# A four-layer graph network on one core: encoder one-hots in pairs and counts stored from ScalarE's queue, attention scores spread by TensorE, result stored window by window

## The chip, the cores and the metric

The kernel runs on one core of a Trainium2 chip. The metric is the device time of one execution in microseconds (us), lower is better. Engine names: PE is TensorE, ACT is ScalarE, DVE is VectorE, POOL is GpSimd, and SP is SyncE, which only issues DMAs here; DMAs can also be issued from ACT's and POOL's instruction streams.

## The reference, cut to what matters

```python
# N = 3125 nodes, E = 50000 edges (sorted by dst), 128 features
h = relu(layernorm(x)); x = x + gcn_twice(h, edges, L0)          # "l0"
h = relu(layernorm(x)); x = x + message_net(h, edge_attr, L1)    # encoder + 3 message layers, "l1"
h = relu(layernorm(x)); x = x + hyper_attention(h, src, dst, W)  # "attend"
h = relu(layernorm(x)); x = x + gcn_twice(h, edges, L3)          # "l3"
return x

# the edge encoder of l1, one row for each edge:
e = layernorm(gelu(edge_attr @ w_edge + b_edge))

# hyper_attention, src is the node and dst the hyperedge of each incidence:
scores = sum(h[src] * W, axis=-1)
w = exp(scores - segment_max(scores, dst)[dst])
out = segment_sum(w / segment_sum(w, dst)[dst] * h[src], dst)
```

## The kernel before, in words

The 3125 nodes are cut into W = 25 windows of R = 125. The sparse graph is turned into a dense matrix of edge counts, `a_rows` in device memory: for each window of receivers, 25 blocks of 128 x 125 bf16 counts. With it, each graph sum is a chain of 25 products.

Most stages are written with `pipeline(engine, count, [(lead, f), ...])`: in step c the engine runs f for item c + lead, for each f in the order listed, and waits with semaphores. The first and last steps are unrolled, the rest is a hardware loop of four steps a turn. An engine does its own list strictly in order.

**The encoder stage** (`encode_and_count`, L783) has 100 steps, four for each window. A step handles 500 edges and a quarter of a window's counts (6, 6, 6 or 8 classes of 125 nodes):

- SP's list is L832, load `raw` (500 rows of 512 bytes, laid on 125 partitions) for step c + 4; L843, store the counts of step c - 1; L837, store `edges` (128 partitions x 2 x 2000 bytes) of step c - 4. A load waits until PE has transposed the tile that used its buffer (`turned`).
- PE's list is L862, transpose `raw` of c + 1; L880, two products of one row that add the bias, once its low part and once its high part; L883, the edge product; L892, transpose the result of c - 3 back; L871, the counting products of step c, of two one-hot tiles in bf16. L871 waits for `taken`, since `ps_c` is one buffer.
- ACT's list is L905, copy of the transposed input of c + 1; L918, gelu; L924, the high part of the encoded edges of c - 4; L911, the counts from PSUM to `a_sb`, with their sums.
- DVE makes the two one-hots (L949), the statistics (L956, L964, L970), the normalised rows (L980) and the low part (L989). POOL takes the root (L936).

A one-hot tile is laid out as [128 edges, 128 places, 8 classes], so the product of class k reads every eighth element.

**The attention stage** (`attend`, L1877): DVE computes the 3125 scores as `s_col`, 125 x 25 (L1925, L1926). PE transposes them (L1985), DVE copies them, SP stores them to device memory (L1909) and loads them back, repeated on 125 partitions, as `srel` (L1911). Then each window needs, on DVE, `member` (L1938), the masked maximum (L1942), its negative (L1945), the weighted sum (L1950), and for an earlier window the bound (L1956), the reciprocal (L1959) and the addition to x (L1962). ACT takes the exponent (L1971) and copies (L1979) what PE transposes (L1995) for its 25 products (L2006).

**The last spread** (`spread`, L1139, called by `gcn`): 25 windows of 25 products (L1234), with `at` loaded on SP (L1255) four windows ahead. After it, `store_result` (L2059) stores x as one DMA in a block of its own (L2066).

Of the kernel before, what the change touches and what calls it, by code (L numbers as in the profile page):

```python
# [23 lines left out]
R = 125  # L24
# [758 lines left out]
def encode_and_count(nc, ctx, K, attr, attr_by_window, w_edge, b_edge, edges, cells, a_dram):  # L783
# [6 lines left out]
    with Part(nc, "encode", ctx) as p:  # L790
        wt, bias = p.sb("wt", [D, D]), p.sb("bias", [1, B, D])
        bias_h, bias_l, ones = p.sb("bias_h", [1, B * D], F32R), p.sb("bias_l", [1, B * D], F32R), p.sb("ones", [1, TILE], F32R)
# [10 lines left out]
        oh_s, oh_r = ([p.sb(f"{n}{b}", [128, 128, 8], BF16) for b in two] for n in ("oh_s", "oh_r"))  # L803
# [8 lines left out]
        begun, chain, bias_split, cell_in, hot, counted, taken = (  # L812
            p.sem(n) for n in ("begun", "chain", "bias_split", "cell_in", "hot", "counted", "taken"))
# [9 lines left out]
        def _(sp):  # L823
            sp.dma_start(cell[:, :, :].rearrange("p w c -> p (w c)"), cells[0, :, :]).then_inc(cell_in, 16)
            sp.dma_start(wt[:, :], w_edge).then_inc(consts, 16)
            for b in range(B):
                sp.dma_start(bias[:, b, :], b_edge.rearrange("(a n) -> a n", a=1)).then_inc(consts, 16)
# [12 lines left out]
            def store_counts(c, m, n):  # L840
                at_least(sp, taken, c + 1)
                width = min(COUNT[m] * R, NP - FIRST[m] * R)
                sp.dma_start(a_dram[bass.ds(n.value, 1), :, FIRST[m] * R:FIRST[m] * R + width].rearrange("a p n -> p (a n)"),  # L843
                             a_sb[m][:, 0:width]).then_inc(a_out[m], 16)

            unsorted = sp.value_load(K.unsorted[0:1, 0:1], min_val=0, max_val=E)
            with sp.If(unsorted > 0):
                pipeline(sp, STEPS, [(4, loads(attr_by_window)), (-1, store_counts), (-4, store)])
            with sp.Else():
                pipeline(sp, STEPS, [(4, loads(attr)), (-1, store_counts), (-4, store)])  # L850
# [5 lines left out]
        def _(pe):  # L856
# [8 lines left out]
            def count(c, m, n):  # L865
# [29 lines left out]
            pe.wait_ge(consts, 16 * (B + 1))  # L895
            pe.wait_ge(bias_split, 3)
# [3 lines left out]
        def _(act):  # L900
# [24 lines left out]
            pipeline(act, STEPS, [(1, copy_in), (0, gelu), (-4, copy_high), (0, take_counts)])  # L925
# [14 lines left out]
        def _(dve):  # L940
            def one_hots(k):
                def f(c, m, n):
# [48 lines left out]
            dve.wait_ge(consts, 16 * (B + 1))  # L991
            nc.vector.tensor_copy(ones[:, :], K.ones[0:1, 0:TILE]).then_inc(bias_split, 1)
            nc.vector.tensor_copy(bias_h[:, :], flat).then_inc(bias_split, 1)
            dve.wait_ge(bias_split, 2)
# [1173 lines left out]
```

## Time and profile before

| | us |
|---|---|
| median of 3 executions | 3603.8 |
| lowest and highest | 3601.85 and 3607.64 |
| the profiled execution | 3606.25 |
| span of its instructions | 3604.4 |
| encoder stage (first load issued to the next stage's first work) | 297.9 to 762.6 |
| attention stage (scores to the next stage) | 3083.8 to about 3350 |
| last spread and store | 3498 to 3604.4 |

Over the span PE is busy 85%, PEld 79%, DVE 67%, ACT 55%, POOL 39%; PE's mean granted clock is 0.917 of full speed. A timeline row gives start, duration and what was done. For a row of SP's queue the duration is how long the issue occupied the queue, not how long the transfer took. A group row gives count, busy time, mean duration and the idle time before the group with what ended it. A windows row gives busy time by engine in a stretch, then clock, the mean busy share of the 16 DMA engines and the rate.

### The profile page before, as it was taken

What the parts mean: (1) busy time and instruction counts of PE and PEld (TensorE: products, weight loads), DVE (VectorE), ACT (ScalarE), POOL (GpSimd) and SP (SyncE); (2) the same over time, 40 slices, a digit from 0 to 9 for tenths busy, and PEclk for the clock granted to TensorE, in tenths of its full rate; (3) what the DMA queues carried; (4) which work ended last, traced back from release to release, by engine and by line L of the source; (5) the groups of instructions that cost most, each with busy time, mean ns of one, the idle gap of its engine ahead of it and who ended that gap; (6) DMA issues with size and microseconds to landing.
All of it is one profiled execution on the core that took longest, in us unless ns stands there. A gap on an engine that the chain in (4) does not pass through costs nothing. (4 is left out here: it accounts for less than half of the span.)

```text
span 3604.4 us, 94981 instructions
## 1 busy us (share of the span) xinstructions
PE 3068.8 (85%) x24240; PEld 2831.0 (79%) x24240; DVE 2410.3 (67%) x6853; ACT 1966.9 (55%) x4522; POOL 1391.2 (39%) x1398
## 2 busy tenths in 40 slices
PE   0526999958878999999799999979999997299787
PEld 0324777738775999999599999969999997299677
DVE  4775888856666666666566666656666666699565
ACT  1233555536546666666466666646666663377344
POOL 0001222210004777776277777717777773000000
PEclk9557989969988999999899999999999998599889
DMA  1003666638654777776377777727777772222246
GB/s 29 0 1 117 215 216 215 217 112 296 221 173 137 214 215 212 216 215 191 98 214 214 214 215 213 215 74 217 214 214 215 214 214 76 81 90 71 95 172 209
DMA packets 462665, 608.49 MB, mean 169 GB/s; under 512 B 52804, under 2 KB 402943, under 8 KB 462459
## 3 DMA queue, kind: packets, MB, share of 16 engines
q1 hardware_dynamic: 398712, 422.13, 38.0%
q0 software_dynamic: 60128, 164.13, 17.5%
q10 hardware_dynamic: 3744, 21.28, 1.4%
q8 instruction: 36, 0.59, 0.1%
q14 instruction: 45, 0.37, 0.0%
HBM read 503.18 MB, written 104.16 MB: 168 GB/s over the span
## 5 line engine op out<-in xcount | busy, mean ns | idle before, releaser
L1703 POOL DMA_INDIRECT l_msg_got<-send_rows,l_msg_idx x1248 | 1238.8, 993 | 527.9 <-issue 473.8
L1847 ACT ACTIVATE l_msg_hid_t<-l_msg_ps,l_b 128x256 f32<-128x256 f32 x1248 | 522.8, 470 | 610.5 <-PE l_msg_ps L1796 610.5
L1805 PE MATMUL l_msg_ps<-l_w,l_msg_hid_t 128*128 128x128 f32 x4992 | 658.3, 274 | 0.0
L1805 PEld LDWEIGHTS l_msg_ps<-l_w,l_msg_hid_t 128*128 128x128 f32 x4992 | 609.9, 191 | 0.0
L1790 PE MATMUL l_msg_ps<-l_msg_edge,l_we_h 128*128 128x256 f32 x2496 | 599.1, 303 | 0.0
L1744 DVE TENSOR_TENSOR l_agg<-l_agg,l_msg_ps_a 125x256 f32 x627 | 264.1, 421 | 308.8 <-issue 308.8
L1731 DVE TENSOR_TENSOR l_msg_msg_b<-l_msg_ps,l_b 128x256 f32<-128x256 f32 x624 | 264.9, 424 | 304.5 <-PE l_msg_ps L1805 303.6
L1790 PEld LDWEIGHTS l_msg_ps<-l_msg_edge,l_we_h 128*128 128x128 f32 x2496 | 429.7, 190 | 0.0
L1784 PE MATMUL l_msg_ps<-ident,l_msg_got 128*128 128x128 f32 x2496 | 376.6, 274 | 40.3 <-DMA l_msg_got<-send_rows,l_msg_idx 40.3
L1796 PE MATMUL l_msg_ps<-l_msg_oh_t,l_msg_near 125*128 125x256 f32 x2496 | 398.9, 282 | 0.0
L1838 ACT CAST l_msg_near<-l_recv_hl 125x512 fp32r x624 | 387.0, 620 | 2.6 <-issue 1.5
L1234 PE MATMUL l_spread_ps<-l_spread_parts,l_spread_at_r 125*128 125x256 f32 x2500 | 328.8, 290 | 29.3 <-ACT l_spread_at_r L1165 28.6
L1790 PE MATMUL l_msg_ps<-l_msg_edge,l_we_l 128*128 128x256 f32 x1248 | 351.3, 281 | 0.0
L1796 PEld LDWEIGHTS l_msg_ps<-l_msg_oh_t,l_msg_near 125*128 125x128 f32 x2496 | 341.5, 190 | 0.0
L1234 PEld LDWEIGHTS l_spread_ps<-l_spread_parts,l_spread_at_r 125*128 125x128 f32 x2500 | 314.1, 196 | 30.2 <-ACT l_spread_at_r L1165 29.2
L1784 PEld LDWEIGHTS l_msg_ps<-ident,l_msg_got 128*128 128x128 f32 x2496 | 288.1, 141 | 44.3 <-DMA l_msg_got<-send_rows,l_msg_idx 43.0
L1814 PE MATMUL l_msg_ps_a<-l_msg_msg,l_msg_oh 128*128 128x256 f32 x1254 | 303.1, 323 | 5.7 <-DVE l_msg_msg L1736 4.9
L1736 DVE SCALAR_TENSOR_TENSOR l_msg_msg<-l_msg_msg_b,l_msg_msg 128x256 fp32r<-128x256 f32 x624 | 262.4, 420 | 3.3 <-ACT l_msg_msg L1853 3.3
L1853 ACT ACTIVATE l_msg_msg<-l_msg_msg_b 128x256 fp32r<-128x256 f32 x624 | 259.2, 415 | 6.8 <-DVE l_msg_msg_b L1731 6.7
L1725 DVE TENSOR_TENSOR l_msg_oh<-iota_f,rel 128x256 fp32r<-128x256 f32 x624 | 261.1, 418 | 0.0
L936 POOL TENSOR_TENSOR encode_rstd<-encode_var,encode_power 125x4 f32<-125x4 f32 x100 | 103.4, 1034 | 352.5 <-DVE encode_var L970 352.5
L1790 PEld LDWEIGHTS l_msg_ps<-l_msg_edge,l_we_l 128*128 128x128 f32 x1248 | 238.3, 191 | 0.0
(333 smaller groups left out, 5018.0 us busy)
## 6 DMA issues: line engine op xcount, KB each, us to landing
l_msg_edge<-edges SPq DMA_DIRECT2D x624, 256.0 KB
l_spread_at<-a_cols SPq DMA_DIRECT2D x75, 800.0 KB, 4.4
edges<-encode_both SPq DMA_DIRECT2D x100, 500.0 KB, 6.3
l_msg_rel_b<-rel_rows SPq DMA_DIRECT2D x624, 64.0 KB
encode_raw<-in_edge_attr SPq DMA_DIRECT2D x100, 250.0 KB
a_cols<-l_spread_at ACTq DMA_DIRECT2D x25, 800.0 KB
l_msg_got<-send_rows,l_msg_idx POOLq DMA_INDIRECT x1248
l_spread_a<-a_rows SPq DMA_DIRECT2D x25, 782.0 KB
```

Of the source, the lines that this page charges most:

```text
L1234: ins = nc.tensor.matmul(ps[b][:, 0:2 * D], at_r[b][:, s, :], parts[:, s, :, :].rearrange("p c d -> p (c d)"), start=(s == 0), stop=(s == ...
L1703: pool.indirect_dma_start(got[m][:, h, :], None, p_dram, bass.IndirectOffsetOnAxis(ap=idx[m][:, h:h + 1], axis=0)).then_inc(gathered[m], 16)
L1731: nc.vector.tensor_tensor(msg_b[q][:, :, :], ps2[q][:, :, 0:D], M.b2[:, :].unsqueeze(1).to_broadcast([128, 2, D]), ALU.add).then_inc(biase ...
L1736: nc.vector.scalar_tensor_tensor(out=msg[q][:, :, 1, :], in0=msg_b[q][:, :, :], scalar=0.0, in1=msg[q][:, :, 0, :].bitcast(F32), op0=ALU.m ...
L1744: nc.vector.tensor_tensor(total, total, ps_a[q][0:R, 0:2 * D], ALU.add).then_inc(banked, 1)
L1784: ins = nc.tensor.matmul(ps1[q][:, c, h * 128:(h + 1) * 128], got[m][:, h, c * 128:(c + 1) * 128], K.ident[:, :], is_transpose=True, start ...
L1790: nc.tensor.matmul(out, weights[:, cols], edge[m][:, part, :], start=False, stop=False, skip_group_check=True)
L1796: ins = nc.tensor.matmul(out, near[q][:, part, cols], oh_t[q][0:R, :], start=False, stop=(c == 1 and part == 0), skip_group_check=True)
L1805: ins = nc.tensor.matmul(ps2[q][:, h, 0:D], hid_t[q][:, c, h * 128:(h + 1) * 128], M.w2[:, c, :], start=(c == 0), stop=(c == 1))
L1814: ins = nc.tensor.matmul(ps_a[q][:, 0:2 * D], oh[m][:, h, :], msg[q][:, h, :, :].rearrange("p c d -> p (c d)"), start=(h == 0), stop=(h == 1))
L1838: nc.scalar.copy(near[q][:, :, :], M.recv_hl[:, bass.ds(w, 1), :, :].rearrange("p a c h -> p (a c) h")).then_inc(near_ready, 1)
L1847: ins = nc.scalar.activation(hid_t[q][:, c, :], ps1[q][:, c, :], ACT.Relu, bias=M.b1[:, c:c + 1])
```

## The change

It has three parts. In the encoder, the one-hots are laid out as [128, 8 classes, 64, 2] and compared pair by pair with `spots` (each number twice, made once) and `lanes`, so that each class is contiguous; the bias becomes one product over 33 partitions (high part on row 0, low part on row 32, zeros between), loaded by eight small DMAs in place of four; and the counts are stored from ACT's queue. In the attention stage the scores are spread without device memory: ACT makes 25 diagonal tiles, PE multiplies each with ones, DVE copies seven banks to `srel`; and DVE's list per window is reordered. In the last spread, each window of the result is stored from SP behind the load of three windows later, and `store_result` is gone. The other three calls of `spread` keep their order.

```diff
-        wt, bias = p.sb("wt", [D, D]), p.sb("bias", [1, B, D])
-        bias_h, bias_l, ones = p.sb("bias_h", [1, B * D], F32R), p.sb("bias_l", [1, B * D], F32R), p.sb("ones", [1, TILE], F32R)
+        wt, bias = p.sb("wt", [D, D]), p.sb("bias", [33, B, D])
+        bias_h, bias_hl, ones = p.sb("bias_h", [33, B * D], F32R), p.sb("bias_hl", [33, B * D], F32R), p.sb("ones", [33, TILE], F32R)
...
-        oh_s, oh_r = ([p.sb(f"{n}{b}", [128, 128, 8], BF16) for b in two] for n in ("oh_s", "oh_r"))
+        spots, lanes = p.sb("spots", [128, W, CELL, 2], BF16), p.sb("lanes", [128, 64, 2], BF16)
+        oh_s, oh_r = ([p.sb(f"{n}{b}", [128, 8, 64, 2], BF16) for b in two] for n in ("oh_s", "oh_r"))
...
-            for b in range(B):
-                sp.dma_start(bias[:, b, :], b_edge.rearrange("(a n) -> a n", a=1)).then_inc(consts, 16)
+            sp.wait_ge(bias_split, 1)
+            for row in (0, 32):
+                for b in range(B):
+                    sp.dma_start(bias[row:row + 1, b, :], b_edge.rearrange("(a n) -> a n", a=1)).then_inc(consts, 16)
...
-                pipeline(sp, STEPS, [(4, loads(attr)), (-1, store_counts), (-4, store)])
+                pipeline(sp, STEPS, [(4, loads(attr)), (-4, store)])
...
-                    ins = nc.tensor.matmul(ps_c[:, k // per, (k % per) * R:(k % per + 1) * R], oh_r[b][:, :, k], oh_s[b][:, 0:R, k],
+                    ins = nc.tensor.matmul(ps_c[:, k // per, (k % per) * R:(k % per + 1) * R],
+                                           oh_r[b][:, k, :, :].rearrange("p l t -> p (l t)"),
+                                           oh_s[b][:, k, :, :].rearrange("p l t -> p (l t)")[:, 0:R],
...
-                for part in (bias_l, bias_h):
-                    nc.tensor.matmul(ps_lin[b][0:TILE, :, :].rearrange("p k d -> p (k d)"), ones[:, :], part[:, :],
-                                     start=part is bias_l, stop=False, skip_group_check=True)
+                nc.tensor.matmul(ps_lin[b][0:TILE, :, :].rearrange("p k d -> p (k d)"), ones[:, :], bias_hl[:, :],
+                                 start=True, stop=False, skip_group_check=True)
...
-            pipeline(act, STEPS, [(1, copy_in), (0, gelu), (-4, copy_high), (0, take_counts)])
+            def store_counts(c, m, n):
+                at_least(act, taken, c + 1)
+                width = min(COUNT[m] * R, NP - FIRST[m] * R)
+                act.dma_start(a_dram[bass.ds(n.value, 1), :, FIRST[m] * R:FIRST[m] * R + width].rearrange("a p n -> p (a n)"),
+                             a_sb[m][:, 0:width]).then_inc(a_out[m], 16)
+            pipeline(act, STEPS, [(-1, store_counts), (1, copy_in), (0, gelu), (-4, copy_high), (0, take_counts)])
...
-                    oh, rows = ((oh_s, R), (oh_r, 128))[k]
-                    at_k = k * (CLASSES + 1) + FIRST[m]
-                    spot = cell[:, bass.ds(n.value, 1), at_k:at_k + COUNT[m]].to_broadcast([128, rows, COUNT[m]])
-                    nc.vector.tensor_tensor(oh[b][:, 0:rows, 0:COUNT[m]], K.number[:, 0:rows, 0:COUNT[m]], spot, ALU.is_equal).then_inc(hot, 1)
+                    oh, at_k, classes = (oh_s, oh_r)[k], k * (CLASSES + 1) + FIRST[m], COUNT[m]
+                    spot = spots[:, bass.ds(n.value, 1), at_k:at_k + classes, :].rearrange("p a c t -> p (a c) t")
+                    nc.vector.tensor_tensor(oh[b][:, 0:classes, :, :], lanes[:, :, :].unsqueeze(1).to_broadcast([128, classes, 64, 2]),
+                                            spot.unsqueeze(2).to_broadcast([128, classes, 64, 2]), ALU.is_equal).then_inc(hot, 1)
...
+            nc.vector.tensor_copy(spots[:, :, :, :].rearrange("p w c t -> p (w c) t"),
+                                  cell[:, :, :].rearrange("p w c -> p (w c)").unsqueeze(2).to_broadcast([128, W * CELL, 2])).then_inc(spread, 1)
...
+            def store(c, m, n):
+                at_least(sp, done, c + 1)
+                sp.dma_start(result[bass.ds((c * R).value, R), :], at(out, c.value)).then_inc(stored, 16)
+            pipeline(sp, W, [(3, load), (-1, store)] if result is not None else [(0, load)])
+            if result is not None:
+                sp.wait_ge(stored, 16 * W)
...
-            sp.wait_ge(s_out, 1)
-            sp.dma_start(s_dram.rearrange("(w p) -> w p", p=R), s_turned[:, :]).then_inc(s_stored, 16)
-            sp.wait_ge(s_stored, 16)
-            sp.dma_start(srel[:, :], s_dram.partition_broadcast(R)).then_inc(s_in, 16)
...
+            for j, chunks in BANKS:
+                dve.wait_ge(widened, chunks[-1] + 1)
+                k = len(chunks)
+                nc.vector.tensor_copy(srel[:, chunks[0] * R:(chunks[0] + k) * R], ps_t[j % 4][0:R, 0:k * R]).then_inc(s_in, 1)
+            dve.wait_ge(s_in, NB)
...
-            pipeline(dve, W, [(1, take_max), (0, weigh), (-2, add)])
+            pipeline(dve, W, [(2, find_members), (1, take_max), (-1, bound), (1, negate), (0, weigh), (-1, invert), (-2, add)])
...
+            act.wait_ge(scored, 1)
+            for s in range(W):
+                if s >= 4:
+                    act.wait_ge(widened, s - 3)
+                nc.scalar.activation(diag[s % 4][:, :], K.ident[0:R, 0:R], ACT.Copy, scale=s_col[:, s:s + 1]).then_inc(diagonal, 1)
...
+            for j, chunks in BANKS:
+                if j >= 4:
+                    pe.wait_ge(s_in, j - 3)
+                for k, s in enumerate(chunks):
+                    pe.wait_ge(diagonal, s + 1)
+                    nc.tensor.matmul(ps_t[j % 4][0:R, k * R:(k + 1) * R], K.ones[0:R, 0:R], diag[s % 4][:, :], start=k == 0,
+                                     stop=s == chunks[-1], skip_group_check=True).then_inc(widened, 1)
+            pe.wait_ge(s_in, NB)
...
-def store_result(nc, ctx, K, out):
-    with Part(nc, "result", ctx) as p:
-        stored = p.sem("stored")
-        block = p.block()
-
-        @block.sync
-        def _(sp):
-            sp.dma_start(out.rearrange("(w p) d -> p w d", p=R), K.x[:, :, :]).then_inc(stored, 16)
-            sp.wait_ge(stored, 16)
```

In the encoder's loop, ACT's stream has one more DMA, and SP's one less (L926 is the store, L903 the copy of the transposed input, L916 gelu, L922 the high part, L909 the counts). Of ACT, now:

```order
L926 DMA a_rows<-encode_a_sb 128x750
L70 REGISTER_ALU
L903 COPY encode_raw_t<-encode_ps_in 128x500
L70 REGISTER_ALU
L916 ACTIVATE encode_act_out<-encode_ps_lin 125x512
L922 CAST encode_both<-encode_ps_out 128x500
L909 ISA
L909 ACTIVATE encode_a_sb,deg<-encode_ps_c 128x750
L926 ISA
```

The store stands between the counts of one step and the copy of the next, behind a wait for the counts (the last row). In the attention stage, one window of DVE's unrolled steps, whose order the loop repeats, before (L1942 is the masked maximum, L1950 the weighted sum):

```order
L1938 TENSOR_SCALAR attend_member<-attend_a 125x3125
L1942 ISA attend_masked,attend_top<-attend_member,attend_srel 125x3125
L1942 ISA attend_top 125x1
L1945 TENSOR_SCALAR attend_ntop<-attend_top 125x1
L1950 ISA attend_masked,attend_den<-attend_masked,attend_a 125x3125
L1950 ISA attend_den 125x1
L1956 TENSOR_SCALAR attend_den<-attend_den 125x1
L1959 RECIPROCAL attend_rden<-attend_den 125x1
L1962 SCALAR_TENSOR_TENSOR x<-attend_ps_o,attend_rden,x 125x128
```

and now:

```order
L1954 TENSOR_SCALAR attend_member<-attend_a 125x3125
L1961 ISA attend_masked,attend_top<-attend_member,attend_srel 125x3125
L1961 ISA attend_top 125x1
L1977 TENSOR_SCALAR attend_den<-attend_den 125x1
L1968 TENSOR_SCALAR attend_ntop<-attend_top 125x1
L1972 ISA attend_masked,attend_den<-attend_masked,attend_a 125x3125
L1972 ISA attend_den 125x1
L1982 RECIPROCAL attend_rden<-attend_den 125x1
L1988 SCALAR_TENSOR_TENSOR x<-attend_ps_o,attend_rden,x 125x128
```

The number of instructions is the same; `member` now belongs to the window after the one whose maximum follows it, the bound moved ahead of the long weighted sum, and the reciprocal behind it.

## Rows read from the trace of the kernel before

**Rows 1.** Windows view, encoder: us, PE, PEld, DVE, ACT, POOL busy, clock, DMA share, GB/s

```profile
400.00:500.00 100.00, 98.00 (x544) 71.29 (x542) 84.97 (x359) 55.10 (x111) 23.26 (x23) 0.91 0.63 215
```

**Rows 2.** Timeline, SP's queue, encoder stage: start us, us taken by the issue, line, tensors

```profile
295.31 1.48 SPq L827 DMA_DIRECT2D encode_bias<-in_L_gnn_b_edge  x4
311.69 0.38 SPq L843 DMA_DIRECT2D a_rows<-encode_a_sb  x1
...
602.55 0.79 SPq L832 DMA_DIRECT2D encode_raw<-in_edge_attr  x1
603.52 2.48 SPq L843 DMA_DIRECT2D a_rows<-encode_a_sb  x1
606.25 0.55 SPq L837 DMA_DIRECT2D edges<-encode_both  x1
607.06 0.80 SPq L832 DMA_DIRECT2D encode_raw<-in_edge_attr  x1
```

**Rows 3.** Waits, encoder stage (second row: SP's queue, 400 to 700 us): us, times, longest

```profile
PE encode_ps_in L862 <- DMA encode_raw<-in_edge_attr: 97.0, 8, 93.7
SPq L837 <- DVE encode_both L989: 3.1, 5, 1.0
```

**Rows 4.** Windows view, end of the encoder stage and of the program

```profile
753.00:757.00 4.00, 1.90 (x8) 1.54 (x8) 2.01 (x4) 1.15 (x2) 0.00 (x0) 0.50 0.84 310
3588.00:3603.00 15.00, 0.00 (x0) 0.00 (x0) 0.00 (x0) 0.00 (x0) 0.00 (x0) 0.51 0.35 106
```

**Rows 5.** DMA issues: KB each, median us from issue to landing

```profile
edges<-encode_both SPq DMA_DIRECT2D x100, 500.0 KB, 6.3
a_rows<-encode_a_sb SPq DMA_DIRECT2D x75, 187.5 KB, 7.5
l_turn_raw<-in_L_gnn_W SPq DMA_DIRECT2D x2, 64.0 KB, 1.7
```

**Rows 6.** Timeline, TensorE in one encoder step, and in the first spread stage

```profile
506.04 0.49 PE L880 MATMUL encode_ps_lin<-encode_bias_l,encode_ones 1*125 1x512 f32 x1
506.38 0.39 PE L880 MATMUL encode_ps_lin<-encode_bias_h,encode_ones 1*125 1x512 f32 x1
508.11 1.52 PE L871 MATMUL encode_ps_c<-encode_oh_s,encode_oh_r 128*128 128x125 bf16 x6
509.45 0.61 PE L862 MATMUL encode_ps_in<-ident,encode_raw 125*128 125x125 f32 x4
509.99 0.49 PE L880 MATMUL encode_ps_lin<-encode_bias_l,encode_ones 1*125 1x512 f32 x1
...
880.67 0.62 PE L1218 MATMUL l_spread_ps_t<-ident,l_spread_a 128*128 128x128 bf16 x8
```

**Rows 7.** Timeline, start of the attention stage

```profile
3088.48 0.33 SPq L1909 DMA_DIRECT2D scores<-attend_s_turned  x1
3110.79 3.41 DVE L1932 TENSOR_REDUCE attend_low<-attend_srel 125x1 f32<-125x3125 f32 x1 [22.34 <-DMA attend_srel<-scores]
3138.09 1.92 PE L2006 MATMUL attend_ps_o<-l_t,attend_wt_t 125*125 125x128 f32 x8
```

**Rows 8.** Groups by form, attention stage

```profile
L1979 ACT COPY attend_wt_t<-attend_ps_t 125x125 f32<-125x125 f32 x24 | 6.3, 265 | 9.4 <-PE attend_ps_t L1995 9.4
```

**Rows 9.** Timeline, VectorE in one attention window

```profile
3200.89 0.97 DVE L1938 TENSOR_SCALAR attend_member<-attend_a 125x3125 bf16<-125x3125 bf16 x1
3209.90 0.98 DVE L1938 TENSOR_SCALAR attend_member<-attend_a 125x3125 bf16<-125x3125 bf16 x1
```

**Rows 10.** Waits in the attention stage

```profile
PE attend_ps_t L1995 <- DVE attend_den L1950: 53.8, 23, 41.2
DVE attend_masked L1942 <- DVE attend_member L1938: 6.7, 25, 0.6
```

**Rows 11.** Chain that ended last: start us, us, what

```profile
3507.54 77.72 PE l_spread_ps L1234 x625
```

**Rows 12.** Timeline, end of the program

```profile
3587.01 0.32 SPq L2066 DMA_DIRECT2D out<-x  x1
```

More of the change, by code:

```diff
@@ L811, in encode_and_count @@
                                "rooted", "norm_done", "back", "high_ready", "low_ready"))
-        begun, chain, bias_split, cell_in, hot, counted, taken = (
-            p.sem(n) for n in ("begun", "chain", "bias_split", "cell_in", "hot", "counted", "taken"))
+        begun, chain, bias_split, cell_in, hot, counted, taken, spread = (
+            p.sem(n) for n in ("begun", "chain", "bias_split", "cell_in", "hot", "counted", "taken", "spread"))
         raw_in = [p.sem(f"raw_in{m}") for m in four]
@@ L838, in store @@
                              both[m][:, :, :, :].rearrange("p c k l -> p c (k l)").bitcast(F32)).then_inc(stored[m], 16)
[L840 to L844, printed above, removed]
             unsorted = sp.value_load(K.unsorted[0:1, 0:1], min_val=0, max_val=E)
             with sp.If(unsorted > 0):
-                pipeline(sp, STEPS, [(4, loads(attr_by_window)), (-1, store_counts), (-4, store)])
+                pipeline(sp, STEPS, [(4, loads(attr_by_window)), (-4, store)])
             with sp.Else():
-                pipeline(sp, STEPS, [(4, loads(attr)), (-1, store_counts), (-4, store)])
+                pipeline(sp, STEPS, [(4, loads(attr)), (-4, store)])
             for m in four:
@@ L893, in transpose_back @@
                 ins.then_inc(back, 1)
-            pe.wait_ge(consts, 16 * (B + 1))
-            pe.wait_ge(bias_split, 3)
+            pe.wait_ge(consts, 16 * (2 * B + 1))
+            pe.wait_ge(bias_split, 6)
             pipeline(pe, STEPS, [(1, transpose_in), (0, linear), (-3, transpose_back), (0, count)])
@@ L1136, in at, with spread @@
     return t[:, bass.ds(w, 1), :].rearrange("p a d -> p (a d)")
-def spread(nc, ctx, K, name, g, bias, out, at_dram, a_dram=None, relu=False, residual=None):
+def spread(nc, ctx, K, name, g, bias, out, at_dram, a_dram=None, relu=False, residual=None, result=None):
     make = a_dram is not None
@@ L1256, in load @@
                                  at_dram[bass.ds(c.value, 1), :, :].rearrange("a p n -> p (a n)")).then_inc(a_in[m], 16)
-            pipeline(sp, W, [(0, load)])
+            def store(c, m, n):
[4 more added lines that the diff above has]
+                sp.wait_ge(stored, 16 * W)
         if make:
@@ L1882, in attend @@
         w_sb = p.sb("w", [128, D])
-        s_col, s_turned = p.sb("s_col", [R, W]), p.sb("s_turned", [W, R])
+        s_col = p.sb("s_col", [R, W])
+        diag = [p.sb(f"diag{m}", [R, R]) for m in four]
         low = p.sb("low", [R, 1])
@@ L1886, in attend @@
         a_sb = [p.sb(f"a{m}", [128, NP], BF16) for m in four]
-        member = p.sb("member", [R, N], BF16)
+        member = [p.sb(f"member{b}", [R, N], BF16) for b in two]
         masked = [p.sb(f"masked{m}", [R, N]) for m in four]
@@ L1941, in take_max, with negate @@
                 dve.sem_inc(begun, 1)
-                nc.vector.tensor_tensor_reduce(out=masked[m][:, :], in0=member[:, :], in1=srel[:, :], scale=1.0, scalar=0.0,
+                nc.vector.tensor_tensor_reduce(out=masked[m][:, :], in0=member[b][:, :], in1=srel[:, :], scale=1.0, scalar=0.0,
                                                op0=ALU.mult, op1=ALU.max, accum_out=top[b][:, 0:1]).then_inc(maxed, 1)
+            def negate(c, m, n):
+                b = m % 2
                 at_least(dve, maxed, c + 1)
+                at_least(dve, exped, c - 1)
                 nc.vector.tensor_scalar(ntop[b][:, :], top[b][:, :], -1.0, None, ALU.mult).then_inc(topped, 1)
             def weigh(c, m, n):
-                b = m % 2
                 at_least(dve, exped, c + 1)
@@ L1951, in weigh, with bound, invert @@
                                                op0=ALU.mult, op1=ALU.add, accum_out=den[m][:, 0:1]).then_inc(weighted, 1)
-            def add(c, m, n):
-                b, w = m % 2, c.value
+            def bound(c, m, n):
                 at_least(dve, weighted, c + 1)
                 nc.vector.tensor_scalar(den[m][:, :], den[m][:, :], 1e-20, None, ALU.max).then_inc(bounded, 1)
+            def invert(c, m, n):
                 at_least(dve, bounded, c + 1)
@@ L1959, in add @@
                 nc.vector.reciprocal(rden[m][:, :], den[m][:, :]).then_inc(inverted, 1)
+            def add(c, m, n):
+                b, w = m % 2, c.value
                 at_least(dve, inverted, c + 1)
@@ L2080, in gcn @@
             spread(nc, ctx, K, f"{name}_spread{n}", g, b, K.x if n else hid, at_dram, a_dram=None if n else a_dram,
-                   relu=not n, residual=K.x if n else None)
+                   relu=not n, residual=K.x if n else None, result=result if n else None)
 def bass_graph_layers(nc, io, out):
@@ L2093, in bass_graph_layers @@
     p_dram = nc.dram_tensor("send_rows", (N, H), F32, kind="Internal").ap()
-    s_dram = nc.dram_tensor("scores", (N,), F32, kind="Internal").ap()
     with ExitStack() as kept:
```

40 lines of the change are left out of this document (21 added, 19 removed).

## The prediction

> **What bounds the kernel now.** I read the engines' totals first and found no single answer (the sum of three stages is what the change touches), then the windows, timeline and waits of those three stages, since each has its own limit.
>
> *Encoder.* The windows view shows PE busy 98 of 100 us, DVE 85, ACT 55, DMA share 0.63 [rows 1]. That looks like a PE limit, and the group "PE waits for raw" seems to agree: only 3.3 us in seven waits beside the first load's 93.7 [rows 3]. But a busy PE is a modelled end, so I compared paces. At the full clock PE goes from one step's bias product to the next in 509.99 - 506.04 = 3.95 us [rows 6], and yet SP issues one load for each step every 607.06 - 602.55 = 4.51 us [rows 2]. SP does not wait for PE to free a buffer: from 400 to 700 us its only waits are 3.1 us for DVE [rows 3]. It is inside its issues: 0.79 for the load, 2.48 for the counts, 0.55 for the edges, with gaps of 0.2 to 0.3 [rows 2]. The same counts store took 0.38 when the queue was idle [rows 2], so some 2.1 us of the 2.48 is the queue being held up by the load in front of it.
>
> Why is it held up? A transfer laid on 125 partitions does not use all DMA engines: the store of x alone on the machine shows a share of 0.35 at 106 GB/s, the 128-partition edge stores 0.84 at 310 GB/s [rows 4], that is 310/0.84 = 369 GB/s with all of them. The loads of raw (500 rows of 512 bytes = 256,000 bytes) have the same 125-partition shape. So the few engines that carry the loads have in each step 256,000/106,000 = 2.42 us of loads, 512,000/369,000 = 1.39 us of edges, and about 200,000/369,000 = 0.54 us of counts (187.5 KB in three steps of four [rows 5], more in the fourth): 4.35 us of 4.51, 96% occupied. As a check, 5 engines with 4.35 and 11 with 1.93 give (21.8 + 21.2)/(16 x 4.51) = 0.60, where the row says 0.63 [rows 1]. I read the stage as bound by these few DMA engines at about 4.35 us a step, with PE (3.95) close behind and DVE (84.97 us in some 22.3 steps, 3.8) third.
>
> *Attention start.* From the scores' store at 3088.48 to DVE's first use of srel at 3110.79 nothing else works: DVE is idle 22.34 us for that DMA [rows 7]. *Attention loop.* One window takes DVE 3209.90 - 3200.89 = 9.01 us [rows 9]; PE waits for DVE 53.8 - 41.2 = 12.6 us in 22 waits, 0.57 a window [rows 10]: DVE leads, PE is 0.57 behind. *End.* The last spread is PE's 77.72 us [rows 11], then one store of x is issued at 3587.01 [rows 12] and the span ends at 3604.4: 17.4 us in which only a DMA runs.
>
> **The change part by part**, against the profiled execution (3606.25, span 3604.4; it lies 2.45 above the median of 3603.8).
>
> *Encoder, PE.* One of two bias products goes: their starts are 0.34 apart [rows 6], so -0.34 a step. The six counting products with stride occupy 509.45 - 508.11 = 1.34 [rows 6]; the nearest contiguous bf16 row is eight in 0.62, 0.08 each [rows 6], so six take 0.47: -0.87. PE's pace becomes 3.95 - 0.34 - 0.87 = 2.74, all of it behind the DMA engines. DVE compares the same number of elements (768 in place of 750 in one of two): nothing, while it stays under 4.35 - 3.8 = 0.55 a step. The trace shows no such paired read; if it ran at half the rate, DVE would be the bound near 4.6. No work for POOL's queue changes.
>
> *Encoder, queues.* SP loses the counts store, 2.48 of its 4.5 us. But the hold-up comes from the load, and it now falls on the edge store behind it, which four buffers cover. What is left to gain is the 4% that the few DMA engines idle because SP's order blocks them: at most 4.51 - 4.35 = 0.16 a step. I take 0.15 on the 75 steps after the start, -11. Bounds: 0 (the rows leave the overlap open), and 4.51 - 3.95 = 0.56 on 90 steps, -50 (the DMA engines were not the limit and DVE with its gaps is). The first steps, before the edge stores begin, are PE's: faster by perhaps -2.5 with the drain at the end. The eight bias loads cost four more issues, 1.48 us [rows 2], before the first load: +1.5. Their prelude on DVE (six small operations and `spots`) is hidden by the first load. ACT gets the store: 2.47 busy a step (55.10 in 22.3 [rows 1]) plus 0.38 if its issue is as short as an unhindered one [rows 2], and about 0.3 for waiting for its own counts: 3.2, hidden. Behind it in ACT's stream stand the copy that PE's next product needs and gelu, which DVE's statistics need; both have a step of slack. Encoder: -11 - 2.5 + 1.5 = **-12**.
>
> The Trainium skill, page "DMA: Bandwidth & Descriptors", section "Issuing engines are not separate DMA queues", says that all queues end on the same 16 DMA engines and that issuing from several saves only the sequencer's time. By it the move to ACT gives nothing beyond SP's time, and the encoder's term would be -1 in place of -12.
>
> *Attention start.* The path from the scores (about 3087.7) to 3110.79, 23.1 us, becomes 25 diagonals, 25 products and seven copies, overlapped. Lower bound by ACT: 25 x 0.265 = 6.6 [rows 8] plus 1 for the first and last link, 7.6. Upper bound by PE at the half clock: a plain f32 product takes two passes (eight rows for four products in 1.92, 0.48 each [rows 7]): 25 x 0.48 + 1 = 13. PE has been idle long, so I take a value nearer the upper, 11: **-12** (bounds -10 and -15.5). The exponent's table load stands behind the diagonals and is covered by DVE's minimum (3.41 [rows 7]).
>
> *Attention loop.* No instruction goes, only the short stalls between dependent ones: `member` to the maximum is 6.7 us in 25 waits, 0.27 each [rows 10], and two or three more of 0.05 to 0.1 around the bound, reciprocal and addition. Lower bound 0.27, upper 0.57, where PE takes over [rows 10]. I take 0.4 on 24 windows: **-9.5** (bounds -6.5 and -13.5).
>
> *End.* The last window's 64 KB store replaces the whole one: about 0.3 issue, 0.6 transfer at 106 GB/s [rows 4] and a landing near 1.7 (the 64 KB row [rows 5]), some 2.9 in place of 17.4: **-14.5** (bounds -13 and -15). On the way, each window of 77.72/25 = 3.1 us [rows 11] loads 819,200 bytes, 2.2 us at 369 GB/s, and now stores 64,000, 0.6 on the few engines: 2.8, under 3.1, with four windows of load ahead. The store's wait for DVE stands in front of a load that waits longer anyway.
>
> Sum: -12 - 12 - 9.5 - 14.5 = -48; profiled 3558, median 3603.8 - 48 = **3556**.
>
> **The rivals.**
>
> *A, the sum above:* 3556.
>
> *B, ACT's issue is held up like SP's, partly.* If the hold-up belongs to what both queues share, ACT's store waits too. Against it: a stretched step gives the DMA engines slack, and the hold-up shrinks (0.38 at the idle start against 2.48 [rows 2]), so it limits itself near 4.7 a step: encoder +18, total 3603.8 - 36 + 18 = 3586. [...] No row shows ACT issuing beside a loaded SP queue.
>
> *C, ACT becomes the bound (slower).* At the full 2.48 ACT needs 2.47 + 2.48 + 0.3 = 5.25 a step, +0.8 on 95 steps, +76: 3603.8 - 36 + 76 = 3644. It decides against the change from +0.38 a step, an issue of some 2.1 us on ACT. For it: in the busy stretch nearly every counts store takes over 2 us on SP.
>
> *D, SP's order was the whole limit.* Then the step falls to DVE's 3.95: -50, total 3603.8 - 36 - 50 = 3518. For it: the sequencer is the thing seen full. Against: the 96% and the 0.63.
>
> **How the numbers follow.** A 0.52, B 0.22, C 0.10, D 0.13, and 0.03 that the terms cancel to within 0.2% (7 us, about what a measurement of this kernel can tell from no change). Faster 0.87, same 0.03, slower 0.10. The range must leave out no more than 0.2: from 3520, which takes in the low bounds of A and half of D, to 3592, which takes in B; C is left out.
>
> **What would show it.** Right: SP's cycle in the encoder stays near 4.3 to 4.4 with the edge store now the long issue; ACT's store issues near 0.4; PE shows waits for raw of tens of us in many pieces and less busy time; DVE waits under 12 us for srel; a window of 8.6; the span ends about 3 us after the last addition. Wrong: ACT's issue over 2 us with PE and DVE waiting for ACT (C), or a step under 4.0 (D); a one-hot group whose mean doubles would make DVE the bound.

## The result, and the profile after

The changed kernel takes 3561.73 us (median of three runs, 3560.43 to 3562.81) against 3603.8: a ratio of 0.988, 95% interval 0.986 to 0.989. The forecast was 3556, a gain of 48 us where 42 came. The profiled run took 3562.81 with a span of 3561.1. Clock figures below are the clock that TensorE was granted, as a share of its full 2.4 GHz; 0.50 is its lower level, 1.2 GHz.

Stage by stage, from the starts of each stage's first instructions in the two traces:

| stage | before, us | after, us | difference | forecast |
|---|---|---|---|---|
| encoder | 468.2 | 462.2 | -6.0 | -12 |
| between encoder and attention (not changed) | 2317.6 | 2316.4 | -1.2 | 0 |
| attention, scores to the first use of srel | 30.6 | 17.1 | -13.5 | -12 |
| attention, windows | 247.2 | 238.4 | -8.8 | -9.5 |
| last layer up to its last spread | 140.6 | 140.6 | 0 | 0 |
| last spread | 88.1 | 89.1 | +1.0 | 0 |
| end | 17.7 | 3.3 | -14.4 | -14.5 |

The rows add up to -42.9; the spans differ by 43.3, and the 0.4 that is left lies before the encoder. Counted from the first instruction of the scores to the next stage's first work, the attention stage of the kernel before runs from 3080.2 to 3358.0, a little wider than the 3083.8 to about 3350 given above.

*Encoder, SP's queue.* The timeline: start us, us taken by the issue, line, tensors.

```profile
599.25 1.42 SPq L840 DMA_DIRECT2D edges<-encode_both  x1
600.93 0.98 SPq L835 DMA_DIRECT2D encode_raw<-in_edge_attr  x1
603.09 2.07 SPq L840 DMA_DIRECT2D edges<-encode_both  x1
605.72 1.00 SPq L835 DMA_DIRECT2D encode_raw<-in_edge_attr  x1
607.44 2.04 SPq L840 DMA_DIRECT2D edges<-encode_both  x1
609.73 1.96 SPq L835 DMA_DIRECT2D encode_raw<-in_edge_attr  x1
```

The counts store is gone from the queue, and still the loads are (609.73 - 600.93)/2 = 4.40 us apart, against 4.51 in [rows 2]. The edge store, 0.55 before, has become the long issue, and now and then the load itself (1.96 in the last row). The hold-up moved to what stands behind a load, as forecast.

*ACT's queue,* the same stretch:

```profile
600.35 1.00 ACT L909 ACTIVATE encode_a_sb<-encode_ps_c 128x1000 bf16<-128x1000 f32 x1 [0.28 <-PE encode_ps_c L868]
...
601.63 0.34 ACTq L926 DMA_DIRECT2D a_rows<-encode_a_sb  x1
602.12 0.58 ACT L903 COPY encode_raw_t<-encode_ps_in 128x500 f32<-128x500 f32 x1 [0.68 <-PE encode_ps_in L859]
```

The store that took 2.48 us on SP issues in 0.34 on ACT, between the 1.42 and 2.07 that SP's own edge stores are held. The row is typical: no issue of a counts store on ACT took longer than 0.34 us between 400 and 700 us, nor longer than 0.41 in the whole stage, though 38 of the 100 began while SP was held over 1.2 us in a load's issue. This refutes rivals B and C.

*Who waits.* Waits (300 to 745 us: total, times, longest), then the windows view (us, PE, PEld, DVE, ACT, POOL busy, clock, DMA share, GB/s), then one tile's line, 400 to 700 us (ns minimum/median/maximum):

```profile
PE encode_ps_in L859 <- DMA encode_raw<-in_edge_attr: 172.0, 68, 95.0
```

```profile
400.00:500.00 100.00, 77.72 (x532) 62.57 (x532) 85.13 (x357) 56.67 (x113) 23.18 (x23) 0.86 0.63 217
```

```profile
L868 PE MATMUL encode_ps_c<-encode_oh_s,encode_oh_r x442: 216/218/313, 401.0 to 697.1; 128*128 128x125 bf16 x148
```

Six counting products of one step, from the timeline (start, us):

```profile
507.04 0.49 PE L868 MATMUL encode_ps_c<-encode_oh_s,encode_oh_r 128*128 128x125 bf16 x6
```

The six take 0.49 us where they took 1.52 [rows 6], close to the 0.47 of the prediction; the recorded median of one fell from 405 ns to 218. PE fell from 98 to 78 us busy of 100 [rows 1], and what PE gained it spends waiting for raw: 77 us in 67 waits beside the first load, where it was 3.3 in seven [rows 3]. The DMA share has not moved from 0.63.

*Attention.* The timeline of the start, DVE and PE's weight loads:

```profile
3080.59 8.34 PEld L2021 LDWEIGHTS attend_ps_t<-attend_diag,ones 125*125 125x125 f32 x50 [35.07 <-ACT attend_diag L2011]
...
3088.80 0.87 DVE L1945 COPY attend_srel<-attend_ps_t 125x500 f32<-125x500 f32 x2 [0.48 <-PE attend_ps_t L2021]
3089.71 3.41 DVE L1948 TENSOR_REDUCE attend_low<-attend_srel 125x1 f32<-125x3125 f32 x1
...
3178.05 0.97 DVE L1954 TENSOR_SCALAR attend_member<-attend_a 125x3125 bf16<-125x3125 bf16 x1
...
3186.63 0.98 DVE L1954 TENSOR_SCALAR attend_member<-attend_a 125x3125 bf16<-125x3125 bf16 x1 [0.27 <-issue]
...
3194.95 0.97 DVE L1954 TENSOR_SCALAR attend_member<-attend_a 125x3125 bf16<-125x3125 bf16 x1
```

The weight loads of all 25 products (x50) fit into 8.34 us, and the minimum starts 9.1 us after the first of them, where it stood 22.34 us waiting [rows 7]. PE and ACT pace the start in turn. One line for each stretch (ns minimum/median/maximum, first and last start), 3081.4 to 3084 us (clock 0.50), then 3085 to 3088.3 (clock 1.00):

```profile
L2011 ACT ACTIVATE attend_diag<-ident,attend_s_col x8: 383/400/400, 3081.0 to 3083.9; 125x125 f32<-125x125 f32 x8
L2021 PE MATMUL attend_ps_t<-attend_diag,ones x14: 415/416/417, 3081.2 to 3083.9; 125*125 125x125 f32 x14
...
L2011 ACT ACTIVATE attend_diag<-ident,attend_s_col x13: 383/384/386, 3084.7 to 3088.1; 125x125 f32<-125x125 f32 x13
```

While PE, idle before, has the lower clock, a product (two rows) starts every 0.42 us, and ACT, which may be only four tiles ahead, makes a diagonal every 0.42 us too. At the full clock a diagonal comes every (3088.1 - 3084.7)/12 = 0.28 to 0.29 us, and PE follows ACT.

A window in the loop takes (3194.95 - 3178.05)/2 = 8.45 us, 8.58 and 8.32 in turn, against 9.01 [rows 9]: 0.56 less, the full way to where PE takes over (0.57 [rows 10]). From the first window's addition to the last one's the 24 intervals take 199.6 us for 209.2, 0.40 less each; the way from srel to the first addition gives 0.8 us back. The windows near both ends take 8.69 us or less in the kernel before too, so the middle ones gain the most.

*End.* Timeline:

```profile
3555.18 2.96 SPq L1272 DMA_DIRECT2D out<-x  x2
...
3557.56 0.29 DVE L1219 TENSOR_TENSOR x<-l_spread_total,x 125x128 f32<-125x128 f32 x1
```

The last addition ends at 3557.85 and the span at 3561.1, 3.25 us later, against 17.7 before (17.4 from the store's issue [rows 12]). In the last spread the loads are now late at times (chain of waits):

```profile
3517.11 6.93 DMA l_spread_at<-a_cols
```

### The profile page after: what moved, and what is told of

It reads as the page before. It is cut to its first block and busy times, and to the rows that moved or that the text cites. A ratio compares the mean times of both kernels' runs of the same rounds, so it can differ in the third digit from the quotient of the medians.

```text
span 3561.1 us, 95017 instructions
## 1 busy us (share of the span) xinstructions
PE 2978.4 (84%) x24189; PEld 2793.9 (78%) x24189; DVE 2405.0 (68%) x6863; ACT 1972.9 (55%) x4547; POOL 1393.7 (39%) x1398
## 3 DMA queue, kind: packets, MB, share of 16 engines
q0 software_dynamic: 60128, 164.13, 17.4%
## 5 line engine op out<-in xcount | busy, mean ns | idle before, releaser
L1247 PEld LDWEIGHTS l_spread_ps<-l_spread_parts,l_spread_at_r 125*128 125x128 f32 x2500 | 312.6, 195 | 31.9 <-ACT l_spread_at_r L1178 30.6
L1808 PEld LDWEIGHTS l_msg_ps<-l_msg_edge,l_we_l 128*128 128x128 f32 x1248 | 238.4, 191 | 0.0
```

What stands on the lines that cost most here:

```text
L1247: ins = nc.tensor.matmul(ps[b][:, 0:2 * D], at_r[b][:, s, :], parts[:, s, :, :].rearrange("p c d -> p (c d)"), start=(s == 0), stop=(s == ...
L1808: nc.tensor.matmul(out, weights[:, cols], edge[m][:, part, :], start=False, stop=False, skip_group_check=True)
```

## The experiments

Every ratio is to runs of the kernel before on the same chip. "Encoder" is the stage's time in the trace of the profiled run.

### Which limit holds the encoder

**The queue alone:** the changed kernel with the counts back on SP.

```
-            pipeline(act, STEPS, [(-1, store_counts), (1, copy_in), ...
+            pipeline(act, STEPS, [(1, copy_in), ...
-                pipeline(sp, STEPS, [(4, loads(attr)), (-4, store)])
+                pipeline(sp, STEPS, [(4, loads(attr)), (-1, store_counts), (-4, store)])
```

> The changed kernel with the counts stored from SP again, nothing else undone. If the few DMA engines that carry the 125-partition loads are the limit of the encoder stage, the queue matters only by its order: the encoder step stays at 4.43 to 4.50 us and the time is 0 to 6 us above the changed kernel's 3561.7. If SP's sequencer was the limit and the move to ScalarE freed it, all of the encoder's gain goes: +6 us or more. If ScalarE's extra issue costs on its stream, the time falls by some us.

Measured 3565.34 us (0.988, 0.986 to 0.990), encoder 464.7 against 462.2. By the profiles the move between queues is worth 2 to 3 us; the ratios, 0.988 with it and without it, do not tell the two apart.

**The few DMA engines:** the changed kernel with each load of raw cut in two.

```
-   sp.dma_start(raw[m][:, :, :], table[...]...).then_inc(raw_in[m], 16)
+   for lo, hi in ((0, 112), (112, TILE)):
+       sp.dma_start(raw[m][lo:hi, :, :], rows[lo:hi, :, :]).then_inc(raw_in[m], 16)
-   at_least(pe, raw_in[m], n * 16 + 16)
+   at_least(pe, raw_in[m], n * 32 + 32)
```

> The changed kernel with each encoder load cut into two DMAs, partitions 0 to 111 and 112 to 124, so that the bytes lie on all DMA engines; the same bytes and one more issue a step. Few-engines theory: the limit of 4.43 us a step goes, the next one is VectorE at 3.9 to 4.0, so the encoder stage shortens by 40 to 50 us, total about 3515. Sequencer theory (SP's order of issues is the limit): one more issue of about 0.3 us a step, 0 to +30 us. Compute theory (VectorE or the chain between engines limits the step): no change within 5 us.

Measured 3495.79 us (0.969, 0.967 to 0.971), encoder 398.3: 64 us less than the changed kernel, from one more DMA a step, and more than the 40 to 50 that I expected. Windows view:

```profile
400.00:500.00 100.00, 78.41 (x628) 62.35 (x629) 99.81 (x428) 66.16 (x133) 27.25 (x27) 1.00 0.81 258
```

The DMA share is 0.81 for 0.63, and DVE, at 99.81 of 100, has become the bound: at 3.75 us a step (gelu to gelu), as the 3.8 of the prediction had it.

**Is it the cutting or the place of the cut?** As before, cut at 115.

```
-   for lo, hi in ((0, 112), (112, TILE)):
+   for lo, hi in ((0, 115), (115, TILE)):
```

> The changed kernel with each encoder load cut into rows 0 to 114 and 115 to 124: as many loads and issues as in e2_split_load, another place of the cut. Theory: what counts is over how many DMA engines the large piece is dealt; 112 rows divide evenly over 16 engines, 115 (as 125) only over 5, which then carry 23 rows' shares each in place of 25. Then the step falls only by some 8% of the load's part: encoder 430 to 460 us, kernel 3530 to 3560. Rival: it is the cutting itself (two transfers in flight in place of one, more issues ahead) that helps: encoder near e2's 398, kernel near 3497. The DMA share of the stretch from 400 to 500 us tells too: 0.81 in e2, near 0.65 by the theory.

Measured 3555.27 us (0.985, 0.983 to 0.987), encoder 456.3.

```profile
400.00:500.00 100.00, 75.20 (x550) 60.07 (x548) 87.62 (x371) 58.09 (x116) 23.75 (x23) 0.93 0.65 223
```

As many transfers as with the cut at 112, and nearly the share and the GB/s of the uncut load. Cutting gives 6 us; three partitions fewer in the large piece give another 456.3 - 398.3 = 58. The stage's first microseconds, when nothing but these loads moves, show why. Windows view of the changed kernel, the cut at 115 and the cut at 112:

```profile
301.00:305.00 4.00, 1.07 (x4) 0.70 (x4) 2.69 (x4) 0.45 (x1) 0.00 (x0) 0.50 0.36 108
...
301.00:305.00 4.00, 1.07 (x4) 0.71 (x4) 2.53 (x4) 0.58 (x1) 0.00 (x0) 0.50 0.37 110
...
301.00:305.00 4.00, 2.40 (x9) 1.70 (x9) 2.96 (x5) 0.79 (x2) 0.00 (x0) 0.50 0.84 223
```

With five loads queued, pieces of 125 or 115 partitions keep a third of the DMA engines' time busy, pieces of 112 keep 84%. What counts is over how many DMA engines the large piece is dealt.

**The same cut on the kernel before:**

> The kernel before with the same cut of each encoder load. Few-engines theory: the step falls from 4.50 to TensorE's 3.95 or a little over, -35 to -50 us, total 3555 to 3570; the counts store's issue on SP falls from 2.4 to about 0.4 us. If TensorE was the limit before, as its 98% busy suggests, no change.

Measured 3590.13 us (0.995, 0.993 to 0.996), encoder 455.2: 19 us less than the kernel before beside it (3609.04), 13 by the encoder of the first profile, where I expected 35 to 50. The issue of the counts store fell to 0.38 us, as expected.

```profile
400.00:500.00 100.00, 97.26 (x574) 70.98 (x573) 88.61 (x378) 58.03 (x118) 23.91 (x24) 1.00 0.72 229
```

PE is the bound here, full at the full clock: with the changed work for PE, the same cut and the counts on the same queue, the stage takes 393.3 (the next run). And the 3.95 that I had read off one pair of products [rows 6] is not PE's pace. The bias products of five steps in the kernel before, where the clock is 1.00:

```profile
352.78 0.50 PE L880 MATMUL encode_ps_lin<-encode_bias_l,encode_ones 1*125 1x512 f32 x1
...
357.66 0.49 PE L880 MATMUL encode_ps_lin<-encode_bias_l,encode_ones 1*125 1x512 f32 x1
...
361.60 0.49 PE L880 MATMUL encode_ps_lin<-encode_bias_l,encode_ones 1*125 1x512 f32 x1
...
365.97 0.49 PE L880 MATMUL encode_ps_lin<-encode_bias_l,encode_ones 1*125 1x512 f32 x1
...
369.92 0.49 PE L880 MATMUL encode_ps_lin<-encode_bias_l,encode_ones 1*125 1x512 f32 x1
```

The steps take 4.88, 3.94, 4.37 and 3.95 us, (369.92 - 352.78)/4 = 4.29 in the mean, and the same four values come round and round in this run (mean 4.28 from 400 to 500 us). A window's four steps differ: one has eight classes and the others six, and in every second step PE waits 0.2 to 0.3 us for VectorE before it transposes the result back. I had picked a short one. So the old kernel stood under two limits a few per cent apart: PE's 4.28, more at a lowered clock, and the few DMA engines, with which the changed kernel takes 4.39 to 4.43 a step. Against the old encoder's mean of 473.6 us (four profiles, below) the encoder change alone is worth 11 us (462.2; 9 with the counts on SP, 464.7), the spread loads alone 18 (455.2), both together 75 (398.3).

**The queue, once the loads are spread:** the cut at 112 and the counts on SP.

> The changed kernel with each encoder load cut into rows 0 to 111 and 112 to 124 (as in e2_split_load) and the counts stored from SP's queue again. If ACT's queue is worth what it was without the cut (encoder 464.65 against 462.2 us), or less because DVE is now busy 99.8% of the stage and SP's issues hide behind it: encoder 398 to 402 us, kernel 3496 to 3500. If SP's order of four issues a step (two loads, a count store, an edge store) is the bound once the loads are spread, its cycle must exceed DVE's 3.75 us: encoder above 405, kernel above 3503.

Measured 3493.94 us (0.968, 0.967 to 0.970), encoder 393.3, 5 us under the 398.3 with the counts on ACT and below both ranges that I had given: once the loads are spread, the move to ACT's queue gains nothing. SP's timeline shows why:

```profile
600.54 1.33 SPq L837 DMA_DIRECT2D encode_raw<-in_edge_attr  x2
602.05 0.38 SPq L848 DMA_DIRECT2D a_rows<-encode_a_sb  x1
603.38 0.56 SPq L842 DMA_DIRECT2D edges<-encode_both  x1
```

The counts store, 2.48 us in [rows 2], takes 0.38 on the same queue behind two loads. The long issue was not the queue's own cost: it was the backlog of the few DMA engines, seen from the queue.

### What the encoder part is worth

The profiles gave 6 us. Putting the whole old encoder into the changed kernel asks the runs themselves.

> The changed kernel with the whole encoder stage as before (the attention and the store of the result as changed). If the stages are independent, as the stage times have it, the encoder takes 468 us and the kernel 3562 + 6 = 3568, up to 3570 if the 2 us that the first sort-out stage after the encoder gave are the encoder's too. If the encoder change is worth the 12 us that the prediction had, with something else given back later: 3574.

Measured 3572.75 us (0.989, 0.987 to 0.991; four runs from 3565 to 3575), encoder 474.2. That is more than the 468.2 of the first profile with the same instructions, so I repeated both beside each other, and took a second profile of the kernel before (e12).

> e7 once more, beside e10 on the same chip. If the encoder part is worth 6 us, e11 is 4 to 8 us above e10; if it is worth the 12 us of the prediction, 10 to 14 us above. e7's four runs lay between 3565 and 3575, so the old encoder itself may vary from run to run by more than the new one.

> The changed kernel once more, beside e11 on the same chip: what the encoder part is worth is open. The profiles gave 468.2 us for its stage before and 462.2 after (6 us), but e7, with the old encoder alone, showed 474.2 (12 us). Expected 3558 to 3566 us, encoder 460 to 464.

> The kernel before once more, for a second profile of its encoder stage: 468 us as in the first one, or 474 as in e7, whose encoder has the same instructions.

Measured: old encoder 3570.87 (0.990, 0.989 to 0.992), changed 3563.1 (0.988, 0.986 to 0.990), 7.8 us apart. Old encoder stages: 468.2, 474.2, 472.4, 479.4 (mean 473.6); new ones: 462.2, 462.0. The 479.4 comes from an execution of 3617.34 us, the slowest of any of the kernel before; without it the mean is 471.6. By these profiles the encoder part is worth 6 to 17 us, 11 in the mean; by the runs side by side, 8.

Where in the stage does it lie? I cut the stage at its tenth and its hundredth gelu (the last). The clock is that of 296 to 346 us, the stage's start.

| profile | clock at the start | to gelu 10, us | gelu 10 to 100 | rest |
|---|---|---|---|---|
| old encoder: before | 0.81 | 52.0 | 400.4 | 15.8 |
| e11 | 0.76 | 53.8 | 402.6 | 16.0 |
| e7 | 0.69 | 56.5 | 401.8 | 15.9 |
| e12 | 0.57 | 60.6 | 402.9 | 16.0 |
| new: changed | 0.80 | 47.8 | 398.6 | 15.8 |
| e4 (encoder as changed) | 0.72 | 49.4 | 396.9 | 16.9 |
| e10 | 0.70 | 49.9 | 394.9 | 17.2 |
| new, counts on SP: e1 | 0.82 | 46.7 | 401.3 | 16.6 |

Two things come out. The first ten steps hold most of the gain, 6.7 us in the mean, and most of the old encoder's spread between executions: it is slower there the lower the clock, 52 us at 0.81 and 61 at 0.57, while the new one goes from 48 to 50. PE had been idle until the first load landed (93.7 us [rows 3]) and has the lower clock at first. From gelu 10 to 100 the new encoder is 5.1 us shorter in the mean, and nearly all of that is gone when the counts go back to SP (401.3, one profile).

The lowered clock touches the old encoder later on too, but costs less there. Windows view of TensorE (us, PE busy, clock, DMA share, GB/s) in e12 at the end of its slow start, in e11, and in the changed kernel:

```profile
330.00:380.00 50.00, 49.38 (x256) 0.81 0.52 176
```

```profile
480.00:530.00 50.00, 48.90 (x239) 0.76 0.59 201
```

```profile
380.00:430.00 50.00, 40.51 (x266) 0.83 0.65 222
```

At 0.76 the old kernel's DMA falls to 201 GB/s, with PE full: PE is the bound there. At 0.83 the new one keeps 222. Most such spells are made good: from 480 to 530 us the first profile has a clock of 0.83, and its steps take 4.76 us each (gelu 40 to 50), but the next ten take 4.22, and over the 50 us the DMA moves its usual 214 GB/s.

### The attention order

The changed kernel with DVE's old order of a window.

```
-pipeline(dve, W, [(2, find_members), (1, take_max), (-1, bound), (1, negate), (0, weigh), (-1, invert), (-2, add)])
+pipeline(dve, W, [(1, find_members), (1, take_max), (1, negate), (0, weigh), (-2, bound), (-2, invert), (-2, add)])
```

> The changed kernel with VectorE's seven pieces of an attention window in the order of before, nothing else undone. If the reorder gives the 8.8 us by which the attention loop became shorter: total about 3570, a window back at 9.0 us in the loop. If the loop's gain came from elsewhere (a warmer TensorE, the loads of a_rows no longer behind the scores): no change.

Measured 3573.2 us (0.990, 0.989 to 0.992), attention windows 247.4 us against 238.4: the order gives the whole gain of the windows. Waits of the window loop, changed kernel first, then this one:

```profile
PE attend_ps_t L2033 <- DVE attend_den L1972: 24.3, 8, 19.2
```

```profile
PE attend_ps_t L2033 <- DVE attend_den L1972: 32.4, 23, 18.9
...
DVE attend_masked L1961 <- DVE attend_member L1954: 5.5, 22, 0.3
```

With the old order PE waits 13.5 us in 22 places for DVE's sum; in the new one 5.1 in seven, and the wait for `member` is not among the rows. PE waits so little for DVE now that a faster DVE should bring little more; no run tries it.

### Against the new bound, DVE

**Two of four normalisations to ACT,** with the cut at 112:

```
+   for k in range(B - LAST, B):   # ACT, LAST = 2
+       nc.scalar.activation(normed[b][:, k, :], act_out[m][:, k, :], ACT.Identity,
+                            bias=low_end[b][:, k:k + 1], scale=rstd[b][:, k:k + 1])
```

The bias, minus the mean times `rstd`, costs one more small operation on DVE and one on POOL each step.

> e2_split_load with two of the four normalisations of a step moved from DVE (busy 99.8% there) to ACT, as an activation with scale rstd and bias -mean*rstd, the bias made by one small operation of DVE (about 0.16 us) and one of POOL. DVE saves 2 x 0.33 - 0.16 = 0.5 us of 3.75 a step; ACT, busy 75% with its accumulator reads, gains 2 x 0.27 us and reaches about 3.35. If DVE is the bound in e2 and ACT or PE comes next at 3.3 to 3.5: encoder 355 to 375 us, kernel 3453 to 3473. If a wait between POOL, ACT and DVE takes DVE's place (the chain variance, root, product, normalise is longer), or PE at some 3.75 is level with DVE: encoder 390 to 400, kernel 3488 to 3498.

Measured 3507.67 us (0.972, 0.971 to 0.974), encoder 408.9: slower than with the cut alone (398.3). My price for the activation was too low: a group line has 487 ns for one, the timeline 0.88 us for a pair, not 0.54. DVE fell to 87 us of 100, and it now waits for ACT (400 to 600 us):

```profile
L942 ACT ACTIVATE encode_normed<-encode_act_out,encode_low_end,encode_rstd 125x128 f32<-125x128 f32 x52 | 22.8, 487 | 0.0
```

```profile
DVE encode_stats L979 <- ACT encode_act_out L924: 25.3, 52, 0.8
```

**The same with ACT relieved:**

```
-   ACT: act.dma_start(a_dram[...], a_sb[m][...])
+   SP:  sp.dma_start(a_dram[...], a_sb[m][...])
-   nc.vector.tensor_scalar(minus[b][:, :], mv[m][:, :, 0:1]..., -1.0, None, ALU.mult)
+   nc.gpsimd.tensor_tensor(minus[b][:, :], mv[m][:, :, 0:1]..., one_less[:, :], ALU.mult)
```

> e8_split_act_normalises with its two burdens taken back: the counts are stored from SP's queue again (ACT's issue of 0.34 us a step goes) and -mean is made on POOL, idle 68% of the time, not on DVE. In e8 ACT came to the end of its step late (3.86 us a step with 0.34 of issue in it, two normalisations 0.88) and DVE waited for its output, 50 us for 89. If ACT's own sequence was the bound of e8: step 3.86 - 0.34 = 3.5 us, encoder 365 to 380, kernel 3465 to 3482. If the bound is the loop over two engines (DVE, POOL, ACT, PE waiting in turn for one another with two buffers), taking the issue away gives little: encoder 395 to 405, kernel 3490 to 3500.

Measured **3467.35 us** (0.962, 0.960 to 0.963), encoder 369.3, the fastest version: 0.962 of the kernel before where the changed kernel has 0.988. Windows view:

```profile
400.00:500.00 100.00, 85.38 (x688) 68.19 (x687) 94.97 (x411) 90.43 (x204) 40.47 (x89) 1.00 0.89 281
```

DVE 95, ACT 90, DMA share 0.89: three limits close together. ACT's own sequence was the bound of the previous version, as expected, or a large part of it; there its 0.34 us of issue may have been dear, while in the changed kernel it is hidden. The two moves were not tried apart, so how much each gave stays open.

## Why the prediction held, step by step

**Bound by the few DMA engines that carry the 125-partition loads:** right for the changed kernel, shown by the cut at 112 against the cut at 115. For the kernel before it is half the truth: there the same cut gave 18 us where it gave 64 in the changed one, since PE was a second limit.

**Encoder -12:** the sum came near (-6 in the first pair of profiles, -11 in the mean), but partly by luck, since two errors cancel. The term "-11", SP's order blocking the few engines, was mis-sized: from gelu 10 on the stage is 5 us shorter, and the counts put back on SP cost 2 to 3 us of the whole stage. One reason: 4.51 was one pair of loads, and over its last 90 steps the old encoder takes 401.9/90 = 4.47 us each in the mean, the new one 396.8/90 = 4.41. So the room above 4.35 was 0.12 a step and not 0.16, and half of that was gained. The term "-2.5", the first steps and the drain, was too small: the first ten steps gave 6.7 us and the drain took 0.7 back. PE's saved work pays there, and where the clock is lowered later.

The reading that failed is "PE's pace 3.95", the shortest of four kinds of step; the mean is 4.28 at the full clock. So PE stood nearly level with the floor of 4.35 that I had reckoned, and above it where the clock was lowered (4.76 at 0.83). How much of PE's saving in the new encoder belongs to the bias product and how much to the one-hots was not tried apart.

The page "DMA: Bandwidth & Descriptors" of the Trainium skill, section "Issuing engines are not separate DMA queues", has the move to another queue save sequencer time only. Both queue runs lie near it (2 to 3 us with the loads whole, no gain with them spread), nearer than my -11 for the queue. The -1 that I had worked out from it for the whole encoder is further off than the -12, as it left out PE's saving too.

**Bias loads +1.5:** the first load was issued at 298.80 for 297.90, +0.9, or +1.3 counted from the stage's start. **One-hots on DVE at no cost:** right (a median of 548 ns for 768 columns); DVE had 15% to spare, and became the bound only once the loads were spread.

**Attention start -12:** -13.5. I took 11 us for what replaces the round trip; it was 9.7 (3080.05, the end of the scores, to 3089.71), between the bounds. Each bound described one part of it: PE at the lower clock made a product every 0.42 us (I had 0.48) until about 3084, then ACT a diagonal every 0.29 (I had 0.265).

**Attention loop -9.5:** -8.8, shown by the reversal (9.0); the 0.4 a window that I took is what the 24 windows gave. **End -14.5:** -14.4. The three terms given for the last store, 0.3, 0.6 and 1.7, make 2.6 and not the 2.9 that I wrote; 3.25 came. No run puts the single store back, but every version with the new stores ends 3.2 us after its last addition, and the kernel before and e12 17.7. The last spread's +1 is within what the same code varies by (86.8 in the profile of e1_counts_on_sp, 89.2 in the second one of the changed kernel, 88.7 in the second one of the kernel before), so the late load in its chain shows no cost.

**Rivals.** B and C (ACT's issue held up): 0.34 us, refuted. D (SP's order the whole limit, a step of 3.95): refuted as a mechanism, since the loads stay 4.4 us apart without the store. Its 3.95 was put down to DVE but was PE's short step; DVE's own pace, 3.75, was reached only with the cut.

## What to carry to other kernels

A long DMA issue can be a symptom: before you move a store to another queue, ask what the transfers in front of it are waiting for, and see over how many DMA engines each is laid. Where two limits lie within a few per cent, each cure alone looks small (11 and 18 us here) and both together can be worth far more than the sum (75), so test a cure on top of the other one. Before you take an engine's pace from one pair of rows, see whether the steps are all alike. And a stage that is bound by TensorE some of the time, at the lowered clock, varies from run to run; compare it by several profiles, or by runs side by side, and look where in the stage they part.

## What the runs showed of the hardware

Loads of 125 partitions, with nothing else moving, kept the DMA share at 0.36 (108 GB/s), pieces of 115 and 10 at 0.37 (110), pieces of 112 and 13 at 0.84 (223). In the full stage the three gave 0.63 (217 GB/s), 0.65 (223) and 0.81 (258), and the last, with DVE relieved, 0.89 (281). A backlog on SP's queue did not hold ACT's queue: 0.34 us beside 2.07. Reading the one-hots contiguously brought six 125-column bf16 products from 1.52 us to 0.49, and one, as recorded, from 405 to 218 ns. ACT's activation with scale and bias from tiles took 487 ns for 125x128, with only the scale from a tile 385 ns for 125x125, where the plain copy of 125x125 out of PSUM took 265 [rows 8].
